# Layer 0: the next iteration's front put piece by piece into the LSTM steps, weights fetched during the Householder steps, and the basis built step by step

**Profile.** The page is one execution under the profiler, slowest core; times in us unless marked ns, Lnnn a source line. Parts: engine busy times, 40 slices in busy tenths (PEclk is TensorE's granted clock), DMA queues, the critical chain, the costliest instruction groups (busy, mean ns, idle before and its releaser), DMA issues. The chain is left out here.

```text
span 2272.5 us, 26917 instructions
## 1 busy us (share of the span) xinstructions
PE 1802.8 (79%) x7726; PEld 1234.4 (54%) x7726; DVE 1413.6 (62%) x6040; ACT 1228.7 (54%) x3035; POOL 276.1 (12%) x267
## 2 busy tenths in 40 slices
PE   3555555569889988998898853898886999999999
PEld 3444444445655646564656442555434667766776
DVE  7999999837777786778778776666564212211220
ACT  3444444447566655655575632877774444445442
POOL 1000000011221131022112111222100000000000
PEclk9999999979999999999999986999997999999999
DMA  3000000010000000000000000100032000000000
GB/s 154 1 1 1 1 1 1 1 42 1 1 0 1 1 0 1 1 1 0 1 1 1 1 0 13 50 26 32 37 108 59 19 10 19 19 10 19 19 19 19
DMA packets 14195, 39.37 MB, mean 17 GB/s; under 512 B 2784, under 2 KB 5216, under 8 KB 13664
## 3 DMA queue, kind: packets, MB, share of 16 engines
q1 hardware_dynamic: 14048, 37.65, 4.6%
HBM read 20.86 MB, written 16.78 MB: 17 GB/s over the span
## 5 line engine op out<-in xcount | busy, mean ns | idle before, releaser
L1345 ACT ACTIVATE layer_gates<-layer_bank,layer_gate_bias 128x256 f32<-128x256 f32 (+2 forms) x624 | 331.4, 559 | 130.6 <-PE layer_bank L1281 119.7
L1281 PE MATMUL layer_bank<-layer_state,layer_w_hh 128*128 128x256 f32 (+2 forms) x768 | 274.2, 438 | 0.0
L2027 PE MATMUL layer_bank<-layer_mixed,layer_w 128*128 128x512 f32 x512 | 223.5, 592 | 0.0
L1072 ACT ACTIVATE layer_normed<-network_x,layer_norm_shift,layer_norm_scale 128x128 f32<-128x128 f32 x400 | 165.6, 480 | 87.7 <-DVE layer_norm_shift L1064 87.7
L1279 PE MATMUL layer_bank<-layer_nodes_by_two,layer_w_ih 128*128 128x512 f32 x416 | 196.5, 607 | 11.0 <-DVE layer_nodes_by_two L1440 7.9
L303 PE MATMUL reduction_ps_x<-reduction_spread 128*128 128x128 f32 (+62 forms) x252 | 87.1, 443 | 135.9 <-DVE reduction_spread L392 132.0
L1281 PEld LDWEIGHTS layer_bank<-layer_state,layer_w_hh 128*128 128x128 f32 x768 | 146.2, 190 | 68.0 <-issue 32.0
L1058 POOL TENSOR_TENSOR layer_norm_scale<-layer_norm_variance,constant_neg_half 128x8 f32<-128x8 f32 x52 | 92.6, 1780 | 627.3 <-DVE layer_norm_variance L1053 627.3
L1279 PE MATMUL layer_bank<-layer_nodes_by_three,layer_w_ih 128*128 128x336 f32 x352 | 134.7, 482 | 33.0 <-DVE layer_nodes_by_three L1448 28.0
L2027 PEld LDWEIGHTS layer_bank<-layer_mixed,layer_w 128*128 128x128 f32 x512 | 95.5, 190 | 111.4 <-issue 111.4
L1279 PE MATMUL layer_bank<-layer_nodes_by_four,layer_w_ih 128*128 128x256 f32 x480 | 139.8, 385 | 18.0 <-DVE layer_nodes_by_four L1463 8.6
(11 more groups left out here) (386 smaller groups left out, 3779.3 us busy)
## 6 DMA issues: line engine op xcount, KB each, us to landing
x_kept<-network_x SPq DMA_DIRECT2D x16, 512.0 KB, 2.6
network_x<-x_kept SPq DMA_DIRECT2D x16, 512.0 KB, 3.6
result<-network_x SPq DMA_DIRECT2D x32, 256.0 KB, 2.0
layer_w_ih<-in_w_ihT SPq DMA_DIRECT2D x1, 1024.0 KB, 5.0
layer_w_hh<-in_w_hhT SPq DMA_DIRECT2D x1, 1024.0 KB, 7.0
layer_w<-in_l_w SPq DMA_DIRECT2D x1, 512.0 KB, 3.9
layer_w<-in_l_w SPq DMA_DIRECT2D x1, 256.0 KB, 3.9
layer_wg<-in_wg SPq DMA_DIRECT2D x2, 64.0 KB, 5.7
```

The source lines that it names most:

```text
L1072: ins = self.nc.scalar.activation(out[:, b, :], x[:, b, :], ACT.Relu, bias=self.shift[s][:, b:b + 1], scale=self.scale[s][:, b:b + 1])
L1281: mm = MM(out, w_hh[:, p - 1, q * P:(q + 1) * P], state[s][:, 0:columns_of(p)], start=False, stop=True)
L1345: activated[s].done(A(gate[s][:, q, 0:n], tile(s, ("gate", *step, q))[:, 0:n], ACT.Tanh if q == 2 else ACT.Sigmoid, bias=bias[:, k:k + 1]) ...
L2027: mm = MM(to[:], w2[:, k, m * P:(m + 1) * P], T2[s][:, k, :, :], start=(k == 0), stop=(k == 1))
```

**Timings so far.**

- median of 3 runs: 2271.55 us (2266.29 to 2273.2)
- the profiled execution: 2274.19 us, span 2272.5 us, mean granted clock 0.957
- PE busy: 1802.8 us (79%)
- VectorE (DVE) busy: 1413.6 us (62%)
- ScalarE (ACT) busy: 1228.7 us (54%)
- GpSimd (POOL) busy: 276.1 us (12%)

**Reference program.**

```python
# layer 0 (h: normed input)
h = relu(einsum('ts,bsh->bth', adj, x @ Wg0 + bg0))
h = relu(einsum('ts,bsh->bth', adj, h @ Wg1 + bg1))
for p in range(1, 5):                      # windows of p nodes
    nw = Tv // p
    wins = h[:, :nw * p, :].reshape(Bv * nw, p, Hd)
    last = _lstm_last(Wih[p - 1], Whh[p - 1], bih[p - 1], bhh[p - 1], wins)
    h = h.at[:, arange(nw) * p + (p - 1), :].set(last)
x = x + h
# layer 1
_, U = eigh(L_norm)                        # of the graph's Laplacian
agg = einsum('mn,bnd->bmd', U.T, features)
out = relu(agg @ W1 + b1) @ W2 + b2
x = x + einsum('nm,bmd->bnd', U, out)
```

**Modification.** In layer 0 the front of iteration i+1 is cut into eight pieces (mix, lin0, lin1, agg1, each in two halves); one piece of a stream stands ahead of the gates of each LSTM step from (2, 0, 0) to (4, 2, 0) of iteration i of that stream, and the two halves of the back of iteration i-1 ahead of its first two steps. The pieces have one PSUM bank of their own for each stream, the gates keep three. Moments for the norm are taken two iterations ahead, and the eigenvalue search is dealt out over the steps anew. Layer 0's weights are issued before the Householder steps. The basis is no longer built in `bands_stage`: each Householder step has one more matmul, a ScalarE copy and a GpSimd subtraction that update it, and five small operations of VectorE in a step go to GpSimd and ScalarE.

```diff
...
+            G.tensor_copy(QT[:].rearrange("p (r a) -> p r a", r=4),
+                          c["ident"][:].rearrange("p (a r) -> p r a", r=4)).then_inc(basis_ready, 1)
+            pool.wait_ge(set_up, 4)
+            for k in range(STEPS):
+                first = k + 1
+                vb0, mask2 = rows[k % 2][:, 0:1], below2[:, first:first + 1]
+                pool.wait_ge(updated, k + 1)
+                G.tensor_tensor(ACM, lap[:, first:first + 1], below[:, first:first + 1],
+                                ALU.mult).then_inc(old_column_ready, 1)
+                pool.wait_ge(norm_ready, k + 1)
+                pool.wait_ge(sign_ready, k + 1)
+                G.tensor_tensor(TT, SG, NR, ALU.mult).then_inc(shift_ready, 1)
+                pool.wait_ge(shift_ready, k + 1)
+                pool.wait_ge(rows_ready, k + 1)
+                G.tensor_tensor(vb0, vb0, TT, ALU.add).then_inc(first_entry_ready, 1)
+                pool.wait_ge(first_entry_ready, k + 1)
+                G.tensor_tensor(FIRST_MASKED, mask2, vb0, ALU.mult).then_inc(first_masked_ready, 1)
+                pool.wait_ge(first_masked_ready, k + 1)
+                pool.wait_ge(tau_ready, k + 1)
+                G.tensor_tensor(FM, FIRST_MASKED, W.taus[:, k:k + 1], ALU.mult).then_inc(factor_ready, 1)
+                pool.wait_ge(basis_ready, k + 1)
+                pool.wait_ge(basis_change_ready, k + 1)
+                G.tensor_tensor(QT[:], QT[:], change[k % 2][:], ALU.subtract).then_inc(basis_ready, 1)
...
+                pe.wait_ge(basis_ready, k + 1)
+                MM(q_rows[:, 0:P], v.to_broadcast([P, P]), QT[:], start=True, stop=True).then_inc(basis_product_ready, 1)
...
+                A(SE, c["ident"][:, k + 1:k + 2], ACT.Copy, scale=SX).then_inc(unit_ready, 1)
...
+                act.wait_ge(basis_product_ready, k + 1)
+                act.wait_ge(scaled_ready, k + 1)
+                if k > 1:
+                    act.wait_ge(basis_ready, k)
+                A(change[k % 2][:], q_rows[:, 0:P], ACT.Copy, scale=VS).then_inc(basis_change_ready, 1)
...
-                dve.wait_ge(column_signs_ready, k + 1)
-                se = done(V.tensor_scalar(SE, c["ident"][:, first:first + 1], SX, None, ALU.mult))
-                own(se - 1)
-                acm = done(V.tensor_tensor(ACM, lap[:, first:first + 1], mask, ALU.mult))
-                own(se)
+                dve.wait_ge(unit_ready, k + 1)
                 dve.wait_ge(norm_ready, k + 1)
                 V.scalar_tensor_tensor(v, SE, NR, x, ALU.mult, ALU.add).then_inc(reflector_ready, 1)
                 dve.wait_ge(sign_ready, k + 1)
-                tt2 = done(V.tensor_scalar(TT2, SG, NR, 2.0, ALU.mult, ALU.mult))
-                tt = done(V.tensor_scalar(TT, SG, NR, None, ALU.mult))
+                done(V.tensor_scalar(TT2, SG, NR, 2.0, ALU.mult, ALU.mult))
                 dve.wait_ge(norm2_ready, k + 1)
-                both = done(V.scalar_tensor_tensor(SUM, NR, NR, N2, ALU.mult, ALU.add))
-                own(both)
-                dve.wait_ge(rows_ready, k + 1)
-                pr = done(V.scalar_tensor_tensor(PR, vb0, TT2, SUM, ALU.mult, ALU.add))
-                own(pr)
-                first_entry = done(V.tensor_tensor(vb0, vb0, TT, ALU.add))
+                own(done(V.scalar_tensor_tensor(SUM, NR, NR, N2, ALU.mult, ALU.add)))
+                own(done(V.scalar_tensor_tensor(PR, FIRST, TT2, SUM, ALU.mult, ALU.add)))
                 V.reciprocal(tau2, PR).then_inc(tau_ready, 1)
-                own(first_entry)
+                dve.wait_ge(first_entry_ready, k + 1)
                 dve.wait_ge(tau_ready, k + 1)
-                fm = done(V.tensor_scalar(FM, mask2, tau2, vb0, ALU.mult, ALU.mult))
-                tv = done(V.tensor_scalar(TV, vb0, tau2, None, ALU.mult))
+                done(V.tensor_scalar(TV, vb[:, 0:1], tau2, None, ALU.mult))
                 dve.wait_ge(product_ready, k + 1)
                 dot = done(V.tensor_tensor_reduce(out=junk[:, 0:n], in0=av_rows[:, 0:n], in1=vb[:, 0:n], scale=2.0,
                                                   scalar=0.0, op0=ALU.mult, op1=ALU.add, accum_out=KD2))
                 dve.wait_ge(column_product_ready, k + 1)
-                own(fm)
+                dve.wait_ge(old_column_ready, k + 1)
+                dve.wait_ge(factor_ready, k + 1)
...
+                V.scalar_tensor_tensor(rest, vb[:, 0:n], U2, rest, ALU.mult, ALU.subtract).then_inc(updated, 1)
...
-def bands_stage(nc, c, lap, T, W):
+def bands_stage(nc, c, lap, T):
...
-            for level in range(LEVELS):
-                G.tensor_tensor(cross[:, level, :], S_all[:], W.pairs[:, level, :], ALU.mult).then_inc(cross_ready, 1)
...
-                MM(ps_c, cross[:, level, :], old[:], start=True, stop=True).then_inc(product_ready, 1)
-                MM(ps_t, ident[:], old[:], start=True, stop=False)
-                if not last:
-                    MM(ps_r, ident[:], oldT[:], start=True, stop=False)
-                pe.wait_ge(product_copied, level + 1)
-                MM(ps_t, oldT[:], minus[:], start=False, stop=True).then_inc(factor_ready, 1)
-                if not last:
-                    MM(ps_r, minus[:], oldT[:], start=False, stop=True).then_inc(factor_ready, 1)
...
+def layer0_weights(nc, ctx, load):
+    t = Tools(nc, ctx, "layer0_weights")
+    w_ih, w_hh = t.sb("w_ih", [P, 4, 4 * P]), t.sb("w_hh", [P, 4, 4 * P])
+    bias, bias_hh = t.sb("gate_bias", [P, 16]), t.sb("gate_bias_hh", [P, 16])
+    wg0, wg1, bg1 = t.sb("wg0", [P, P]), t.sb("wg1", [P, P]), t.sb("bg1_rows", [P, P])
+    adjT_pairs = t.sb("adjT_pairs", [P, P])
+    loaded = t.sem("loaded")
+    with nc.Block() as block:
+        @block.sync
+        def _(sp):
+            for dst, src in ((w_ih[:], load["w_ihT"]), (w_hh[:], load["w_hhT"]), (bias[:], load["b_ih"]),
+                             (bias_hh[:], load["b_hh"]), (wg0[:], load["wg0"]), (wg1[:], load["wg1"]),
+                             (bg1[:], load["bg1"].partition_broadcast(P)), (adjT_pairs[:], load["adjT_pairs"])):
+                sp.dma_start(dst, src).then_inc(loaded, 16)
+    return w_ih, w_hh, bias, bias_hh, wg0, wg1, bg1, adjT_pairs, loaded
...
+        front_steps = [(kind, h) for kind in ("mix", "lin0", "lin1", "agg1") for h in range(2)]
+        beside = dict(zip(lstm[2:], front_steps))
+        beside[lstm[0]], beside[lstm[1]] = ("back", 0), ("back", 1)
+        def front_of(i, step):
+            kind, h = beside.get(step, (None, 0))
+            n = i - 1 if kind == "back" else i + 1
+            return (n, kind, h) if kind and 0 <= n < ITERATIONS else None
...
+            def front(s, name):
+                n, kind, h = name
+                to = bank_of(s, name)
+                if previous_in_bank(s, name):
+                    wait_for_reader(pe, s, previous_in_bank(s, name))
+                if kind == "mix":
+                    if h == 0:
+                        norm.wait(pe, n, s)
+                    for b in range(HALF):
+                        mm = MM(to[:, b * P:(b + 1) * P], H[s][:, h * HALF + b, :], g["adjT_by_four"][:],
+                                start=True, stop=True)
+                if kind == "lin0":
+                    front_activated[s].wait(pe, (n, "copy", h))
+                    mm = MM(to[:], wg0[:], G[s][:, h * HALF:(h + 1) * HALF, :], start=True, stop=True)
+                if kind == "lin1":
+                    front_activated[s].wait(pe, (n, "relu0", h))
+                    for b in range(HALF):
+                        mm = MM(to[:, b * P:(b + 1) * P], M[s][:, h * HALF + b, :], wg1[:], start=True, stop=True)
+                if kind == "agg1":
+                    front_combined[s].wait(pe, (n, "bias1", h))
+                    for b in range(HALF):
+                        mm = MM(to[:, b * P:(b + 1) * P], G[s][:, h * HALF + b, :], adjT_pairs[:], start=True, stop=True)
+                if kind == "back":
+                    combined[s].wait(pe, (n, "state", *lstm[-1]))
+                    for b in range(HALF):
+                        mm = nc.tensor.transpose(to[:, b * P:(b + 1) * P],
+                                                 by_four[s][:, h * HALF + b, :, :].rearrange("p r a -> p (r a)"),
+                                                 c["ident"][:])
+                front_ready[s].done(mm, name)
...
+            for f in front_steps:
+                for s in S:
+                    front(s, (0, *f))
+            for i in range(ITERATIONS):
+                for step in lstm:
                     for s in S:
+                        if front_of(i, step):
+                            front(s, front_of(i, step))
+                        gates(s, i, step)
...
+            for i in range(ITERATIONS):
+                for step in lstm:
                     for s in S:
+                        gates(s, i, step)
+                        if front_of(i, step):
+                            front(s, front_of(i, step))
```

(208 more changed lines are left out.)

481 lines of the change are left out of this document (140 added, 341 removed).

**Forecast.** TensorE was taken to set layer 0's pace, VectorE's chain of small operations to matter in a Householder step. Sum: 2271.5 - 18 (gap) - 75 (layer 0) - 12 (Householder steps) = 2166 us, between 2125 and 2220.

**After the run.** Faster: a run takes 3.4% less time than it did.

The changed kernel takes 2191.38 us (median, 2191.18 to 2193.62) against 2269.88 us before, measured beside it: a ratio of 0.9657, with a 95% interval of 0.9639 to 0.9674. So 78 us are gone. The profiled span fell from 2272.5 to 2189.6 us, the mean granted clock rose from 0.957 to 0.964.

What follows compares the result with a forecast made beforehand.

Steps and rivals of the forecast that it cites:

- the three stages that gained: The gap ahead of layer 0, layer 0 and the Householder steps: 18, 75 and 12 us less.
- Layer 0 was forecast at 75 us: Layer 0: pieces fill TensorE's waits, 8 times 9 us or 72 us, and some 3 us come from the clock.
- 3 us of waits are left in each iteration: Layer 0: of TensorE's 12.1 us of waits per iteration, 3 us stay, for VectorE's search and bias additions share its queue.
- the 9 us of waits: Layer 0: TensorE's waits per iteration that the pieces were to fill, 8 times 9 us, 72 us.
- The Householder steps were forecast at 12 us: Householder steps: five small operations leave VectorE, 0.1 us less a step, 12 us over 126 steps.
- GpSimd's four dependent operations: Householder step: the masked factor comes to stand behind these, 0.23 us or more each; only 0.1 us a step is gained.
- The gap was forecast at 18 us: Between Householder steps and layer 0: basis product and weight fetch leave VectorE's 20.36 us wait, so 18 us go.
- 2.4 us of barriers: Gap between Householder steps and layer 0: estimated remainder of the 20.36 us wait.
- The rival: Householder steps bound by GpSimd at 4.1 us, 105 us more; layer 0 gains 5 us per iteration; 2318 us; slower 0.05.

**Why the prediction was right in direction and wrong in its terms.**

The prediction, 2166 us between 2125 and 2220, named the three stages that gained, and 2191 us lie in its range. That the point came within 25 us is luck in part: layer 0 gave 40 us less than forecast, the Householder steps 21 us more, and the two misses offset each other. Either alone would have left the time in the range.

The kernel became 78 us faster because of three things, the first two shown by undoing them, the third in part. Five small VectorE operations left each Householder step: with them back the kernel took 2225.1 us, 34 more. Layer 0 has a new order, with the next front's pieces in the LSTM steps: with the old order it took 2222.8 us, 31 more. And the gap ahead of layer 0 closed: with the weights fetched late again it took 2196.4 us, 5 more; the rest of the gap's 20 us goes with the basis product that left it, which was not undone by itself.

1. **Layer 0 was forecast at 75 us and gave 35.** The step that failed was "3 us of waits are left in each iteration". 7.6 of 11.6 us were left, and the granted clock stayed at 0.98. The forecast took nearly all of TensorE's waits for gaps that a piece can fill, and VectorE's total of 82 us per iteration for harmless beside 107 us, as if it were spread evenly. But GpSimd counts for the eigenvalue search with two-input operations over 128x1024 of 2.4 us, and an operation of VectorE with two inputs in SBUF that starts behind one takes 2.65 us in place of 0.51. By the Trainium skill, "SBUF — State Buffer", section "Who interferes with whom", a VectorE instruction with two SBUF inputs contends with a GpSimd instruction that reads SBUF, for its second input comes through a read interface that the two share. The trace agrees for these operations of GpSimd (all 25 of VectorE's such operations that start within one are held; of the 49 with one input, or with one of their two in PSUM, none is). It doesn't agree for GpSimd's one-input operation of 3.88 us, within which VectorE's two-input operations took their usual time (0.51 us), but for the one that starts 0.02 us behind it. Behind the held operations ScalarE's tanh waited 4.92 us, the gates behind it in its queue came late, TensorE stood 3.46 us, and was granted half its clock (0.50) for the next microseconds.
   With GpSimd's product and sum cut to one element, and nothing else changed, an iteration fell from 102.0 to 95.6 us, TensorE's idle time from 7.6 to 3.5 us, the clock rose to 1.00, and the kernel took 2136.6 us, 55 less. So the 3 us that the forecast left would nearly have held without the counting. But not all of the 9 us of waits that it meant to close were the pieces' to close: the same cut in the kernel before took TensorE's idle time from 11.6 to 8.0 us, so that the new order closes 4.0 us with the counting and 4.4 us without it. In all that cut gave 36 us in the kernel before, against 55 us here. In layer 0 alone it gave 41.2 against 51.4 us, about what VectorE's operations are held: 20 of them for 40.2 us in the old order, 25 for 49.7 us in the new. The rest of the difference is not explained. The trace before the change already showed such a hold-up: one operation of the cell of 2.63 us, with GpSimd's product of 2.35 us beside it.
2. **The Householder steps were forecast at 12 us and gave 33.** The step that failed was that GpSimd's four dependent operations would eat most of what VectorE saved: 0.1 us was left of a step. A step of 3.27 us became one of 3.00. Two of the five operations stood ahead of the one that forms the step's reflector and gave nothing: it starts 1.24 us into the step in both (1.28 us on average of the steps in both), and now waits for ScalarE. The three behind it counted nearly in full, for there VectorE's small operations followed one another: reciprocal 0.21 us and dot product a further 0.17 us earlier. 0.11 us came back ahead of the operation that forms the new column; what took them is open, as the profile puts a wait there down to GpSimd once and to TensorE once in 126 steps. So GpSimd's chain cost this step at most these 0.11 us: its operations took 0.19 to 0.20 us and ran beside VectorE's own. Whether an operation moved from VectorE to GpSimd helps is left open by the Trainium skill ("Perfetto Trace Analysis", "Optimizing Scalar/DVE Operations": it "might not help", since they share an SBUF read port). For these operations of 128x1 it did here, as the 34 us show.
3. **The gap was forecast at 18 us and gave 20**, with an estimate of 2.4 us of barriers left, which no run shows; VectorE now waits 1.50 us there. What the sum left out is that the issue of eight transfers ahead of the steps holds the other engines: the first column starts 4.3 us later, and with the weights fetched late again it starts at its old time.
4. **The rival**, GpSimd's chain and its whole-matrix subtraction bounding a step at 4.1 us (2318 us in all), fell: the basis in the steps cost 2.1 us in 126 steps (391.8 us with it, 389.7 without).

What stays open: why iterations without counting still leave 3.5 us of TensorE idle, and why the kind of iteration with three of the four pieces of the search is then the shorter of the two (95.2 against 97.0 us). What the pieces give without the moments and the search dealt anew is open too.

**What to carry to other kernels.**

Before a share of waits is booked as gain, look in the trace for single operations that last several times as long as others of their shape, and at what runs on the neighbouring engine then: an engine's busy total hides them, a new order doesn't close them, and it can put more operations in their way. In a chain of small dependent operations on one engine, an operation taken off it is worth its spacing where this engine sets the pace (0.38 us for three here) and nothing where the next operation waits for another engine (two here). Where a fetch is moved forward, its issue has a price at its new place.

**What the runs showed of the hardware.**

- GpSimd's two-input operations (128x1024, 2.4 us) made VectorE's operations of 0.51 us with two inputs in SBUF last 2.65 and 2.53 us; all 25 operations with two such inputs that started within one were held. Its one-input operation of 3.88 us did not, but for the operation that started 0.02 us behind it (1.15 us in place of 0.23, in all 16 cases; why is open). Its two-input operation over 128x8 (1.64 us) held none either.
- The kernel without these operations was 55 us of 2191 shorter; the hold-ups came through ScalarE's queue and TensorE's granted clock (0.50 in the 2 us window behind a wait of 3.46 us), while GpSimd itself was busy only 20% of the span.
